# Graph network kernel: ACT's row fetches at one chunk in eight super-chunks in every layer, 32 offsets a load

### What is the reference?

```python
edge_index = jnp.stack([src, dst])
x = _layernorm(x + _L0_gnn_ref(x, edge_index, ...))           # segment_sum(x[src], dst), then an MLP with elu
x = _layernorm(x + _L1_gnn_ref(x, src, dst, edge_attr_32, ...))
#   messages = relu([x[src], x[dst], edge] @ mW1 + mb1) @ mW2 + mb2;  segment_sum(messages, dst);  MLP
x = _layernorm(x + _L2_gnn_ref(x, edge_index, ...))
#   h = relu(batch_norm(l2norm(mean(x[src]) @ Wl1 + b1 + x @ Wr1)))
#   out = l2norm(mean(h[src]) @ Wl2 + b2 + h @ Wr2) + x
x = _layernorm(x + _L3_gnn_ref(x, weight, src, dst, edge_type_16))
#   segment_sum over edges of x[src] @ weight[edge_type]
```

### What was edited?

`ACT_STEPS` becomes one number, 8, in place of 16, 16, 8, 16, 8. ACT then serves 20 super-chunks in layer 0 (10 before) and 24 in each other layer (12 before in layers 1 and 3), and in these three layers it issues 16 rows at each step where it issued 8. GpSimd leaves those 34 chunks out. The offsets of the rows are loaded 32 at a time into 32 registers, where it was 16.

```diff
 ACT_BUFS = 2
-ACT_STEPS = [16, 16, 8, 16, 8]
-ACT_AT_ONCE = 16
+ACT_STEPS = 8
+ACT_AT_ONCE = 32
+ACT_PIECE = P // ACT_STEPS
 ACT_ROWS = SUPERS // 2
-ACT_SUPERS = [range(49 if p == 0 else n + 1, SUPERS - 1, n) for p, n in enumerate(ACT_STEPS)]
+ACT_SUPERS = [range(41, SUPERS - 1, ACT_STEPS)] + [range(ACT_STEPS + 1, SUPERS - 1, ACT_STEPS)] * 4
...
             def some_rows(p, s, registers, starts):
 
-                piece = P // ACT_STEPS[p]
-                at = (s + ACT_STEPS[p] + 1 - ACT_SUPERS[p][0]) * piece
+                at = (s + ACT_STEPS + 1 - ACT_SUPERS[p][0]) * ACT_PIECE
                 k, e = at // P, at % P
                 if at < 0 or k >= len(ACT_SUPERS[p]):
                     return
...
                 if at % ACT_AT_ONCE == 0:
                     starts[:] = row_starts(act, registers, p, ACT_ROWS + ACT_SUPERS[2].index(ACT_SUPERS[p][k]), e)
-                for i in range(piece):
+                for i in range(ACT_PIECE):
                     row(act, p, ROW_BUFS + k % ACT_BUFS, e + i, starts[(at + i) % ACT_AT_ONCE])
```

### What did one profiled run look like?

One profiled execution on the slowest core, in us unless ns is written; L12 is line 12 of the kernel. 1 busy time (PEld: TensorE's weight loads), 2 busy tenths in 40 slices (PEclk: granted clock), 3 DMA queues, 4 the chain that ended last, 5 costly groups with the idle time before them and its releaser, 6 DMA issues.

```text
span 14122.1 us, 127811 instructions
## 1 busy us (share of the span) xinstructions
PE 4868.4 (34%) x23790; PEld 4142.9 (29%) x23791; DVE 2583.9 (18%) x6055; ACT 1309.7 (9%) x2785; POOL 7165.5 (51%) x7594
## 2 busy tenths in 40 slices
PE   3433333344444444222222223554555211111111
PEld 2322222244444444222222223333334211111111
DVE  2111111122222222111111112222222100001011
ACT  1111111101111111000000001111111000000000
POOL 6654444455555555444444445555555444444444
PEclk6555555566666666555555555555555555555555
DMA  2111111122222222111111111222222110001110
GB/s 57 28 23 22 23 22 23 23 66 65 66 64 66 66 66 56 20 20 20 21 21 21 20 21 47 62 63 61 62 62 63 33 19 18 18 18 19 19 18 18
DMA packets 460729, 529.13 MB, mean 37 GB/s; under 512 B 220578, under 2 KB 287616, under 8 KB 459848
## 3 DMA queue, kind: packets, MB, share of 16 engines
q0 software_dynamic: 242880, 349.17, 11.6%
q1 hardware_dynamic: 93785, 88.18, 2.2%
q10 hardware_dynamic: 123247, 83.52, 2.0%
HBM read 442.93 MB, written 77.29 MB: 37 GB/s over the span
## 4 chain that ended last, share of the span: by engine, by line
SPq 59%; issue 36%; PE 2%; DVE 1%; another core or an unknown queue 1%; ACT 0%; ACTq 0%; DMA 0%; DVEq 0%
SPq L391 49%; SPq L383 8%; PE PAG L1282 1%; PE PH L1282 1%; SPq L471 1%; SPq L469 1%; SPq L468 0%; PE NB L1282 0%; SPq L422 0%; DVE G L1153 0%; SPq L343 0%; ACT G L755 0%; ACTq L391 0%; ACTq L383 0%
## 5 line engine op out<-in xcount | busy, mean ns | idle before, releaser
L1282 PE MATMUL PAG<-OH,G 128*64 128x96 f32 (+2 forms) x12126 | 2140.4, 363 | 5272.5 <-DVE AGG L941 1268.8
L1282 PEld LDWEIGHTS PAG<-OH,G 128*64 128x64 f32 (+2 forms) x12126 | 1950.1, 238 | 5500.8 <-issue 3728.9
L520 POOL DMA_INDIRECT G<-rel_tab,IDX x1507 | 1421.6, 943 | 1624.4 <-PE PAG L1282 898.4
L520 POOL DMA_INDIRECT G<-x_tab,SRC x1507 | 1424.7, 945 | 1508.5 <-PE PAG L1282 789.0
L520 POOL DMA_INDIRECT G<-far_tab,SRC x1527 | 1440.6, 943 | 1353.6 <-DVE HT L1215 869.6
L520 POOL DMA_INDIRECT G<-in_x,SRC x1525 | 1440.6, 945 | 1314.5 <-PE PAG L1282 675.7
L520 POOL DMA_INDIRECT G<-h_tab,SRC x1524 | 1437.7, 943 | 1109.5 <-PE PAG L1282 442.6
L941 DVE TENSOR_TENSOR AGG<-AGG,PAG 64x96 f32 (+2 forms) x980 | 244.0, 249 | 7651.4 <-PE PAG L1282 3961.0
L1282 PE MATMUL PH<-HT 128*128 128x128 f32 x3136 | 641.2, 387 | 1142.8 <-DVE HT L979 981.4
L1282 PEld LDWEIGHTS PH<-HT 128*128 128x128 f32 x3136 | 592.9, 291 | 1183.0 <-DVE HT L979 1007.7
L905 DVE TENSOR_TENSOR OH<-CONST,DREL 128x768 f32<-128x768 f32 x980 | 926.7, 946 | 3.0 <-issue 2.2
(11 more groups left out here) (173 smaller groups left out, 4088.9 us busy)
## 6 DMA issues: line engine op xcount, KB each, us to landing
GROWS<-x_tab SPq DMA_DIRECT2D x4096, 0.2 KB
GROWS<-rel_tab SPq DMA_DIRECT2D x4096, 0.2 KB
GROWS<-in_x SPq DMA_DIRECT2D x3584, 0.2 KB
GROWS<-h_tab SPq DMA_DIRECT2D x3456, 0.5 KB
rel_tab<-STG ACTq DMA_DIRECT2D x200, 250.0 KB
GROWS<-far_tab SPq DMA_DIRECT2D x3072, 0.5 KB
GROWS<-x_tab ACTq DMA_DIRECT2D x3072, 0.2 KB
GROWS<-rel_tab ACTq DMA_DIRECT2D x3072, 0.2 KB
```

The costliest lines, as they stand in the source:

```text
L520: pool.indirect_dma_start(out=G[:, h, j, 0:tabs[p].shape[1]], out_offset=None, in_=tabs[p], in_offset=bass.IndirectOffsetOnAxis(ap=numbers ...
L1282: return nc.tensor.matmul(dst, lhsT, rhs, start=start, stop=stop, skip_group_check=True)
```

### What were the times without the change?

| | before |
|---|---|
| median of 3 runs | 14132.75 us (14131.45 to 14146.51) |
| profiled execution, its own time | 14124.03 us |
| its span in the trace | 14122.1 us |
| busy: PE, DVE, ACT, POOL | 34%, 18%, 9%, 51% |
| mean granted clock of TensorE | 0.572 |
| indirect gathers of POOL, by layer | 1525, 1527, 1507, 1524, 1507 |
| rows fetched by SP, by layer | 3584, 3072, 4096, 3456, 4096 |
| rows fetched by ACT, by layer | 1280, 1536, 3072, 1536, 3072 |

### Did it help?

Run time stayed within half a per cent, up by 0.19%.

| | before | after |
|---|---|---|
| median of 42 runs | 14136.90 us (14100.54 to 14171.79) | 14163.11 us (14126.14 to 14197.06) |
| profiled execution, its own time | 14124.03 us | 14173.3 us |
| its span | 14122.1 us | 14171.4 us |

The ratio is 1.0019, with a 95% interval of 1.0014 to 1.0025: the change made the kernel slower by 0.19%, some 26 us. The forecast was 0.58% slower.

The account below looks back on a forecast made before the run. Queue SP was taken to set the pace. To 14133 us came about 100 us for ACT's added rows, less some 20 us from fewer gathers, about 80 us net, giving 14215 us, range 14060 to 14370.

Parts of the forecast that it names:

- SP's row fetches set the pace, not GpSimd.: Whole kernel: the chain that ended last lies 49% in SP's row fetches, 8% in its offset loads; GpSimd isn't awaited.
- The net price of doubling ACT's rows is 0.2 us a super-chunk, about 100 us in all.: Layers 0, 1 and 3: twice the ACT rows cost 0.2 us net a super-chunk, about 100 us together.
- A gather less gives SP back about 0.6 us.: Layers 0, 1 and 3: each gather less may return SP about half of 1.25 us, some 20 us in all.
- The larger load halves the number of loads; nothing is counted for it.: ACT's offset loads: the larger load halves the number of loads for the same offsets, counted as nothing.
- In layer 3 the rows hold ACT and delay the ReLU by up to 2.7 us.: Layer 3: sixteen rows hold ACT about 2.7 us longer before the gathered tile's ReLU, in part hidden by four slots.
- The strongest way to the other side: Whole kernel: ACT's fetches don't slow SP; 34 chunks give back 1.9 us each, 65 us, for 14068 us; chance of faster 0.24.

### Why was the prediction right in its direction and wrong in its size?

The forecast was 14215 us, 0.58% slower; measured were 14163 us, 0.19% slower. The main cause of the outcome: giving ACT twice the rows makes the kernel faster, and loading 32 offsets at once takes that gain back and a little more. This is shown on one chip. There the change with 16 offsets a load took 0.9932 of the kernel before (13949.96 against 14052.08 us), and the change as it is, with 32, took 1.0007 of it (14067.44 us). On another chip the kernel with only the larger load, at the old shares, took 1.0005 of the kernel before (0.9994 to 1.0015), no cost. Whether the load costs only together with the doubled rows or only on some chips is open; layer 2 below speaks for the chip.

- *SP's row fetches set the pace, not GpSimd.* Right for layers 1, 2 and 4, where the chain of waits runs through SP's rows and loads after the change too, and in the main for layer 0, where they have 44% of it (60% before). In layer 3 the chain moved to ACT's queue, which had 36% of it in rows and loads where SP had 46% before; SP ended that layer's rows 300 us early.
- *The net price of doubling ACT's rows is 0.2 us a super-chunk, about 100 us in all.* This is the step that failed, and its sign was wrong: the doubled shares alone, with 16 offsets a load, took 102 us off the kernel. The price came from a comparison of layer 0 with layer 2, which differ in more than ACT's share: ACT was busy for 248 of 2200 us in one and 121 of 2600 us in the other. On a second chip, with the share doubled in layers 0 and 1 alone (and the larger load), the kernel took 0.9968 of the time, and layer 0 went from 2816 to 2784 us: ten gathers less gave 32 us, 3 us each. In layer 3 alone, with 16 a load, doubling came to 1.0006 there, no difference.
- *A gather less gives SP back about 0.6 us.* The direction fits, but the size was too small by a factor of five in layer 0, and no run shows why a gather less is worth 3 us. In layer 0 of the changed kernel the next row of SP follows after 0.35 us on the mean when GpSimd issues no gather within 1 us, and after 0.92 us when it does. Whether ACT issues rows too matters little (0.38 and 0.85 us). The Trainium skill, page "DMA: Bandwidth & Descriptors", section "Issuing engines are not separate DMA queues", says that DMAs from all engines run on the same 16 DMA engines and that issuing from several only saves sequencer time. The trace agrees: sequencer time is what is short here (SP's row fetches, with its loads, stretch over 2699 of the 2789 us of layer 0, while the DMA engines are 12% busy), and ACT's queue adds some of its own.
- *The larger load halves the number of loads; nothing is counted for it.* This is the second step that failed: the term was put at nothing and is the largest, 117 us on the one chip. A load of 32 takes 2.14 us at least and a load of 16 1.19 us, and the number is halved, so their sum does not grow (380 us in layer 3, and 420 with 16). What grows is the unevenness. With 16 rows a step a load of 32 falls into every second step. In layer 3 these steps went from 15.66 to 17.02 us and the others from 10.30 to 9.42, a mean of 0.24 us more. Over 196 steps that is 47 us; it is the 44 us by which the layer was longer, read in another way, and no explanation of them. Two loads of 16 back to back in every second step gave the same steps (17.23 and 9.52 us) and no gain (1.0035, on a third chip). So the place counts and not the size of the instruction, as far as runs on different chips can tell. That uneven steps are what costs is argued and not shown. One more load of 16 in every second step, with the old shares, made the steps of layer 3 more uneven (15.87 and 9.42 us; with the old shares and loads of 32 they were 15.54 and 10.62) and the kernel faster, 14041.23 us against 14109.75 for the kernel before.
- *In layer 3 the rows hold ACT and delay the ReLU by up to 2.7 us.* Right in kind: the ReLU starts 3.10 us after its input instead of 0.99. But the same lateness with layer 3's share doubled alone and 16 a load cost nothing measurable (1.0006). The traces show what stands against it. From VectorE's addition for one super-chunk to that for the next it took 17.40 us with the old share (and the larger load) when the next one has SP's rows and 12.20 us when it has only gathered ones; with the doubled share it took 12.99 us for either. The ordinary super-chunks got slower, and SP's rows no longer come late.
- *The strongest way to the other side was that ACT's fetches don't slow SP, and the kernel takes 65 us less.* That is the way it went with 16 offsets a load, by 102 us.

Two wrong terms, a price of 100 us that is a gain of 102, and a cost of 0 that is 117 us, nearly cancelled; that the forecast had the right direction is luck.

What stays open: why the load of 32 costs 19, 31 and 19 us in layers 0, 1 and 2, where ACT is not on the chain for long. SP's stretch of rows and loads takes longer there (0.743 us a row instead of 0.737 in layer 0, 0.881 instead of 0.871 in layer 1), which is the same difference told by the row; no run shows how ACT's loads bring it about. In layer 2 the share was always one in eight, so the load is the only difference: 2909.4 us with 16 and 2928.4 with 32 on one chip, 2932.8 and 2935.4 on another. So the cost depends on the chip, and the change with 16 a load was timed on one chip only. A ReLU shortened by 0.7 us in layer 3 gained 30 us with the change and 32 us without it, so ACT's activations are not what singles the change out.

### What carries over to other kernels?

Where an engine issues small pieces of work between steps that others wait for, time each placement of them. A load that serves two steps made one of them long and cost 117 us here, more than any overhead that it saved; yet another added load in every second step gained 69 us, so even pieces are something to try and no rule. Price each part of a compound change by itself, the one that looks like bookkeeping too. Two layers of one kernel that differ in more than the parameter are no experiment on that parameter.

### What did the runs show of the hardware?

A single-row DMA whose offset stands in a register took SP's queue 0.32 us in the median (0.35 on the mean) where GpSimd issued no gather within 1 us, and 0.92 us on the mean where it did; the longer intervals in layer 0 of the changed kernel cluster near 0.7, 1.4 and 2.1 us. Sixteen such rows on ACT's queue took 5.26 us in one step (the change with 16 a load) and 9.22 us in another (the change). A load of 16 registers on ACT's queue took 1.2 us behind an activation and 5.1 us in the median, 6.4 at most, right behind ACT's four stores in layer 3, with no activation running; what it waits for there is open. And one added load in every second step of layer 3, meant as a hindrance, made the kernel faster by 0.49% (14041.23 against 14109.75 us): half a per cent hangs here on where ACT's queue spends some 0.5 us a step.
